# Moving the low half, a bank, the gates, an input copy and a residual sum in the group loop of a fused attention and expert kernel

**Profiler page.** How to read it: one execution, slowest core, us unless ns; L and a number is a source line. 1 busy time by engine, 2 the same in 40 slices (tenths; PEclk the granted TensorE clock), 3 DMA queues, 4 the chain that set the end, 5 groups by cost and what they waited for, 6 DMA issues and landing times.

```text
span 1196.6 us, 31570 instructions
## 1 busy us (share of the span) xinstructions
PE 1042.1 (87%) x10784; PEld 872.0 (73%) x10785; DVE 708.9 (59%) x1778; ACT 444.9 (37%) x924; POOL 387.7 (32%) x391
## 2 busy tenths in 40 slices
PE   4897888989899898998989762299999999999995
PEld 3786677777777777777767551288888888888884
DVE  1402386678777787777877645165555555555552
ACT  1364444344444444444444330133333333323331
POOL 3100122144333343334423344013333333333333
PEclk9899898999999999999999875599999999999998
DMA  8496031333133331333313368563433333333332
GB/s 296 131 335 227 10 115 37 114 141 135 62 111 114 141 132 58 114 118 141 132 49 121 112 238 301 156 178 53 57 52 46 51 52 53 49 53 48 49 53 27
DMA packets 110005, 133.53 MB, mean 112 GB/s; under 512 B 61232, under 2 KB 99184, under 8 KB 102416
## 3 DMA queue, kind: packets, MB, share of 16 engines
q1 hardware_dynamic: 90032, 108.58, 28.0%
q0 software_dynamic: 14496, 19.18, 9.5%
q10 hardware_dynamic: 5440, 5.28, 1.3%
HBM read 63.42 MB, written 59.36 MB: 103 GB/s over the span
## 4 chain that ended last, share of the span: by engine, by line
PE 46%; issue 24%; DVE 15%; DMA 8%; POOL 4%; SPq 1%; ACT 1%; POOLq 0%; DVEq 0%; ACTq 0%
PE bank L537 46%; DVE w_all L1201 4%; DMA w_all<-w_split 4%; DVE hid_s L1335 3%; DMA out<-ys,tails 2%; DVE w_all L1195 2%; POOL shift L462 1%; POOL rstd L467 1%; DMA rows_by_expert<-pad_row 1%; DVE w_all L1209 1%; DVE w_all L1221 1%; POOL rstd L454 1%; DVE w_all L1216 1%; DVE w_all L1191 1%; DVE w_all L1249 1%
## 5 line engine op out<-in xcount | busy, mean ns | idle before, releaser
L537 PE MATMUL bank<-w_all 32*128 32x64 f32 (+5 forms) x6016 | 447.9, 280 | 63.4 <-DVE base L1171 16.4
L537 PEld LDWEIGHTS bank<-w_all 32*128 32x128 f32 (+4 forms) x6016 | 354.0, 159 | 138.2 <-issue 62.0
L537 PE MATMUL bank<-sxt,w_all 128*128 128x256 f16 x1872 | 212.2, 274 | 37.0 <-DMA tails<-rows_by_expert 36.8
L1109 ACT ACTIVATE stage<-bank,b_all 128x256 f32<-128x256 f32 x312 | 130.7, 470 | 269.7 <-PE bank L537 268.6
L537 PEld LDWEIGHTS bank<-sxt,w_all 128*128 x1872 | 183.3, 98 | 59.9 <-issue 37.6
L537 PE MATMUL bank<-w_all,hid_s 128*128 x1872 | 210.8, 273 | 2.3 <-DVE hid_s L1468 0.8
L537 PEld LDWEIGHTS bank<-w_all,hid_s 128*128 128x128 f16 x1872 | 181.9, 98 | 26.4 <-issue 5.0
L526 POOL DMA_INDIRECT out<-ys,tails x78 | 128.0, 1641 | 34.5 <-issue 33.2
L1466 DVE CAST hid_s<-stage 128x512 f16<-128x512 f32 x156 | 67.3, 431 | 90.8 <-ACT stage L1109 85.9
L1468 DVE TENSOR_TENSOR hid_s<-stage,hid_s 128x512 f16<-128x512 f32 x156 | 108.3, 694 | 5.4
L449 POOL TENSOR_TENSOR pool_tick<-pool_tick 128x1 f32<-128x1 f32 x94 | 20.3, 215 | 267.5 <-DVE ys L1482 132.9
(11 more groups left out here) (158 smaller groups left out, 1045.9 us busy)
## 6 DMA issues: line engine op xcount, KB each, us to landing
stage<-fw SPq DMA_DIRECT2D x16, 1024.0 KB, 6.9
z_weights<-w_all SPq DMA_DIRECT2D x8, 2048.0 KB, 8.2
w_all<-z_weights SPq DMA_DIRECT2D x16, 1024.0 KB, 8.4
w_split<-hid_s SPq DMA_DIRECT2D x16, 1024.0 KB, 4.9
w_all<-w_split SPq DMA_DIRECT2D x8, 2048.0 KB, 8.8
w_all<-x_t SPq DMA_DIRECT2D x16, 256.0 KB, 2.9
out<-acc ACTq DMA_DIRECT2D x16, 256.0 KB, 2.1
sxt<-rows_by_expert SPq DMA_TRANSPOSE x156
```

The lines of the kernel that those rows point to most:

```text
L537: return nc.tensor.matmul(o, l, r, start=first, stop=last, skip_group_check=True)
L1109: last = A(hid[:, f, :], bank[n][:, (f % 2) * TB:(f % 2 + 1) * TB], ACT.Gelu_apprx_tanh, scale=1.0 / W_SCALE, bias=b1_all[:, bass.ds(e, 1) ...
```

**Starting point.**

| what | value |
|---|---|
| median time, 3 runs | 1199.04 us (1198.0 to 1206.77) |
| the profiled execution | 1198.33 us, its span 1196.6 us |
| TensorE matmul busy | 1042.1 us (87%) |
| VectorE busy | 708.9 us (59%) |
| ScalarE busy | 444.9 us (37%) |
| GpSimd busy | 387.7 us (32%) |
| one loop pass: from one low half on VectorE (start 436.34 us) to the next (473.70 us) | 37.36 us |

**Task.**

```python
x = x + attn(cond(x, cond_8))       # x: 64 sequences x 64 tokens x 256 features, fp32
z = cond2(x, cond_8)                # per-sequence weights: x @ w_bot[b] + bias
h = layernorm(z, ln1_g, ln1_b)
z = z + softmax_attention(h)        # 16 heads of 16 features, then @ Wo
m = layernorm(z, ln2_g, ln2_b)
probs = softmax(m @ Wg)             # 8 experts, the two best are kept, weights normed to sum 1
moe = sum_k wts[k] * (gelu(m @ W1[e_k] + b1) @ W2[e_k] + b2)
out = x + z + moe
```

**Change tried.** Seven edits in the group loop. The low half (`split_low`) moves from ahead of the masked scores to just after `keep_lora`, ahead of `keep_z2`. The transposes of the second norm go to PSUM bank 7 instead of bank 5, and the waits follow. The first six steps of `rank_rows` become `gates`, done ahead of `keep_x1t`; ScalarE's exponentials of the router come one place earlier. GpSimd copies the group's inputs `xt` to a new tile `x_keep`, after its four shifts of the pass before that group's `keep_x1t`, and the residual of `keep_x1t` reads the copy; the load of the next inputs now waits for that copy and for `y0_ready` instead of `x1t_kept`. The sum `acc + z` moves from VectorE (end of `finish_z2`) to GpSimd (`residual`, between the second and the first norm's powers).

```diff
         tick_s = sb("tick_s", [P, 2])
         pool_tick = sb("pool_tick", [P, 2])
+        x_keep = sb("x_keep", [P, CH, GT])
         stats = sb("stats", [P, 2, NT, 6])
         mv = sb("mv", [P, 2, NT, 2])
...
             def x_in(i):
 
-                sp.wait_ge(s["x1t_kept"], START + i)
+                sp.wait_ge(s["y0_ready"], START + i)
+                sp.wait_ge(s["x_copied"], START + i)
                 sp.dma_start(xt[:, :, :], x_t[:, :, bass.ds(i * GT, GT)]).then_inc(s["xt_in"], 16)
 
...
                 G.tensor_tensor(rstd[:, 1, :], var_e[:, 1, :], expo[:], ALU.pow).then_inc(s["rstd2_made"], 1)
 
+            def residual(i):
+
+                pool.wait_ge(s["z2_kept"], START + i + 1)
+                pool.wait_ge(s["x1_kept"], START + i + 1)
+                G.tensor_tensor(acc[:, :, :], acc[:, :, :], z[:, :, :], ALU.add).then_inc(s["acc_made"], 1)
+
+            def keep_x(i):
+
+                pool.wait_ge(s["xt_in"], START + i * 16 + 16)
+                pool.wait_ge(s["x1t_kept"], START + i)
+                G.tensor_tensor(x_keep[:, :, :], xt[:, :, :], scale_w[:, 1:2].unsqueeze(2).to_broadcast([P, CH, GT]), ALU.add).then_inc(s["x_copied"], 1)
+
             def expert_rows(i):
 
...
                                              in_=rows[:, t, :].bitcast(I32), in_offset=None).then_inc(s["scattered"], 16)
 
-            def groups(h, finish=True, send=True):
+            def groups(h, finish=True, send=True, more=True):
 
                 if finish:
                     second_norm(h - 1)
+                    residual(h - 1)
                 first_norm(h)
                 if send:
...
                     expert_rows(h - 1)
                 shifts(h)
+                if more:
+                    keep_x(h + 1)
 
 
...
             G.memset(v_pair[:], 0.0).then_inc(s["pairs_cleared"], 1)
             pool.wait_ge(s["pairs_cleared"], START + 1)
+            keep_x(0)
             groups(0, finish=False, send=False)
             groups(1, send=False)
-            with pool.Fori(2, NG) as h:
+            with pool.Fori(2, NG - 1) as h:
                 groups(h)
+            groups(NG - 1, more=False)
             second_norm(NG - 1)
+            residual(NG - 1)
             scatter(NG - 2)
             expert_rows(NG - 1)
...
             def first_norm(i):
                 wait("hn1_made", i * NT + NT)
-                wait("mt_kept", i)
                 to_features(bank[5], hn[:, 0, :, :]).then_inc(s["ht_ready"], 1)
 
             def softmax_operands(i):
                 wait("ht_kept", i + 1)
-                wait("ctxt_kept", i)
+                wait("mt_kept", i)
                 project(bank[7], fk_s, ht).then_inc(s["kb_ready"], 1)
                 wait("logits_kept", i)
...
             def second_norm(i):
                 wait("m_made", i + 1)
-                to_features(bank[5], m_tm).then_inc(s["mt_ready"], 1)
+                to_features(bank[7], m_tm).then_inc(s["mt_ready"], 1)
 
             def gating(i):
...
                 wait("mt_ready", i + 1)
                 wait("gate_ready", i)
-                nc.scalar.copy(mt[:, :, :], bank[5][:, :].rearrange("p (c t) -> p c t", c=CH)).then_inc(s["mt_kept"], 1)
+                nc.scalar.copy(mt[:, :, :], bank[7][:, :].rearrange("p (c t) -> p c t", c=CH)).then_inc(s["mt_kept"], 1)
 
             def router(i):
...
                     keep_y(i)
                 exponentials(h, 0)
-                exponentials(h, 1)
                 if finish:
                     router(g)
+                exponentials(h, 1)
                 exponentials(h, 2)
                 exponentials(h, 3)
...
                 wait("z_ready", i)
                 wait("x1_ready", i)
-                V.tensor_tensor(x1t[:, :, :], bank[2][:, :].rearrange("p (c t) -> p c t", c=CH), xt[:, :, :], ALU.add).then_inc(s["x1t_kept"], 1)
+                wait("x_copied", i + 1)
+                V.tensor_tensor(x1t[:, :, :], bank[2][:, :].rearrange("p (c t) -> p c t", c=CH), x_keep[:, :, :], ALU.add).then_inc(s["x1t_kept"], 1)
 
 
...
                                                  op0=ALU.mult, op1=ALU.add)
                 ins.then_inc(s["m_made"], 1)
-                wait("x1_kept", i + 1)
-                V.tensor_tensor(acc[:, :, :], acc[:, :, :], z[:, :, :], ALU.add).then_inc(s["acc_made"], 1)
 
             def route(i):
...
                                        op0=ALU.mult, op1=ALU.subtract).then_inc(s["split_made"], 1)
 
-            def rank_rows(i):
+            def gates(i):
                 def step(ins):
                     then(ins, "route_steps", i * ROUTE_STEPS)
...
                 step(V.tensor_reduce(two_sum[:, :], ex[:, :, :], AX_X, ALU.add))
                 step(V.reciprocal(two_sum[:, :], two_sum[:, :]))
+
+            def rank_rows(i):
+                def step(ins):
+                    then(ins, "route_steps", i * ROUTE_STEPS)
+
                 wait("scattered", i * (K * NT * 16))
                 V.tensor_tensor(rows[:, :, G_AT:ID_AT].bitcast(F32), ex[:, :, :], two_sum[:, :].unsqueeze(2).to_broadcast([P, NT, E]), ALU.mult)
...
                     keep_lora(i)
                 if finish:
+                    split_low(g)
                     keep_z2(g)
                     finish_z2(g)
...
                     for half in range(2):
                         V.memset(v_pair[half * T:half * T + T, :, :, PV + half:PV + half + 1], 1.0).then_inc(s["v_ones"], 1)
-                if finish:
-                    split_low(g)
                 if begin:
                     for r in range(NR):
...
                 if finish:
                     route(g)
+                    gates(g)
                 if begin:
                     keep_x1t(i)
...
             split_low(NG - 1)
             route(NG - 1)
+            gates(NG - 1)
             keep_ranks(NG - 1)
             rank_rows(NG - 1)
```

More of the change, by code:

```diff
@@ L241, in bass_adaln_attn_ffn @@
                  "qb_ready qb_kept kb_ready kb_kept kp_kept qp_kept vb_ready vb_kept smax_ready max_kept shift_made st_ready p_kept "
-                 "pv_ready ctx_kept ctxt_ready ctxt_kept wo_ready z2_kept acc_made mt_ready mt_kept gate_ready lg_made "
+                 "pv_ready ctx_kept ctxt_ready ctxt_kept wo_ready z2_kept acc_made x_copied mt_ready mt_kept gate_ready lg_made "
                  "logits_kept ex_made stage_in high_made split_made split_out m_made rows_made ranks_ready ranks_kept pos_made scattered acc_out "
```

**Predicted.** The prediction took TensorE as nearly always busy in the group loop, with only short waits to win. About -0.35 us a pass, or -5 us over 15 passes with the expert part unchanged, gave 1194 us (1182 to 1206 us).

**After the run.** Slower: a run takes 0.95% more time than it did.

| | time, median | lowest to highest | runs |
|---|---|---|---|
| kernel before | 1197.92 us | 1191.61 to 1206.77 | 8 |
| changed kernel | 1208.44 us | 1202.71 to 1211.64 | 8 |

The ratio is 1.0095, with a 95% interval of 1.0062 to 1.0128: the change costs about 1%. The profiled execution of the changed kernel took 1204.61 us, with a span of 1202.4 us.

The account below looks back on a forecast made before the run.

Parts of the forecast that it names:

- about 0.4 us of the wait for the masked scores comes back in each pass: TensorE's 0.55 us wait for masked scores: moving the 2.28 us low half from ahead of them returns about 0.4 us.
- the copy puts the load back to where it was: Next input load: GpSimd's copy after its four shifts takes about 1.2 us, turning the 0.4 us into a longer wait.
- the wait of 0.38 us for the context goes: TensorE's wait for VectorE's weighted context: gates done early let VectorE reach it sooner, so the 0.38 us goes.
- GpSimd's sum takes 1.2 us, or up to 2.1 us if VectorE holds it up: Sum moved from VectorE (0.69 us): about 1.2 us on GpSimd, up to 2.1 us if VectorE's normalising steps delay it.
- 0 to 0.3 us were forecast: VectorE's decays after z: no gain if GpSimd's sum is quick, start about 0.3 us later if it is slow.
- The sum of the pass: Group-loop pass of 37.36 us: -0.4 to -0.1 us, plus up to 0.3 us less if the input load lands sooner.

**Why the prediction was wrong.**

The forecast was 1194 us (1182 to 1206 us), a little faster; measured were 1208.44 us against 1197.92 us, slower by 0.95% (interval 0.62% to 1.28%).

**Where the falls come from.** TensorE's idle time lies in other places than before. Moving the second norm's transposes to another bank let the first norm's transposes start 0.3 to 0.4 us sooner, but the scores' start is set by VectorE's decays, so the same time came back there and that wait grew from 0.67 to 1.03 us. The kernel before with the bank move alone took 1207.04 us, ratio 1.0067 (1.0031 to 1.0104), with its undisturbed pass unchanged and 10 falls in eleven passes: the bank move is shown to be a source. The input load is a second one, less cleanly shown. Its wait grew from 0.56 to 0.89 us, because it is issued 0.51 us later behind the scores' start (11.55 against 11.04 us), and 5 of the 8 falls lie there. With the copy undone it grew to 1.35 us, the wait at the scores stayed 1.03 us, and there were 18 falls; but half of them lie at the scores, and the pass was 0.3 us longer too. With the load early and the bank move undone the kernel took 1190.28 us with six falls left, and most of what it won is its shorter pass of 36.51 us.

**That about 0.4 us of the wait for the masked scores comes back in each pass, as the low half leaves its place: this failed.** In eight of eleven passes the wait was 0.55 us, and it is 0.55 us in the changed kernel too. VectorE is free sooner and then sits idle for 2.22 us until TensorE's scores arrive; it starts masking 2.07 us behind the scores' start in both traces. The low half had filled a gap that was there anyway. In the other three passes the move did pay, by a path that the forecast didn't have: there GpSimd's low rows had held up the low half, which took 3.2 us instead of 2.28 us, and the wait was 1.4 us. These passes were 0.84 us longer and are gone, which makes 0.23 us a pass on average.

**That the copy puts the load back to where it was: the size was off.** The copy takes 1.04 us (1.2 us forecast), but the 0.4 us that was to pay for it didn't come in most passes, and the load is 0.51 us late. What the forecast also missed is that the early gates hold back the x1 sum: with the copy undone, the load went out 0.89 us later than before, and the kernel took 1225.83 us. The copy thus made part of the gates' harm good.

**That the wait of 0.38 us for the context goes: right, but it wasn't won.** The wait for the load, just ahead of it, grew by 0.33 us in the passes shown. In an undisturbed pass of the changed kernel the wait for the context isn't there, although the gates take longer than the forecast had them, with two 16-element steps of 0.97 and 0.96 us that take 0.17 us each in the kernel before.

**That GpSimd's sum takes 1.2 us, or up to 2.1 us if VectorE holds it up: right in size, wrong in who waits.** It takes 1.25 us, and VectorE's two normalising steps beside it take 1.73 us instead of 0.88 us. The decays start 7.56 us behind the start of the 24 matmuls ahead of them, instead of 7.50 us, so 0.06 us later; 0 to 0.3 us were forecast.

**The sum of the pass** was about -0.35 us, from -0.4 to -0.1 us and up to 0.3 us less. It came out at -0.08 us for the commonest pass, and at -0.31 us on average over the eleven (37.28 us without a fall, against 413.47 us for eleven). The average is near the forecast by luck, as most of it is the three long passes that are gone. So is the end result without the falls: the kernel with the filled waits took 0.44% less than the kernel before, 0.42% were forecast, but in the traces only 1.6 us of its gain lie in the eleven passes. The tail, which the forecast didn't price, is 4.75 us shorter in the changed kernel: the expert part's first matmul comes 108.6 us behind the last reciprocal instead of 113.1 us. The slabs of expert weights are loaded earlier there, as the low half is made earlier; that this is what shortens the tail is only argued.

**What to carry to other kernels.**

Before trading waits of an engine that is nearly always busy, ask where each wait will go: a move that shortens one wait while the chain is set by something else only puts the idle time elsewhere, and on TensorE that can cost more than the wait itself, through the clock (with the bank move alone 0.4 us of idle time went elsewhere in a pass, and the kernel took 0.67% longer). A pass whose length is unchanged isn't proof that a change is neutral; compare the granted clock, and all the passes one by one, not only their average or one pass that is taken for all: here the falls and the three passes with the low half held up both lie outside the commonest pass. Where work is put in front of a load's release (here the gates ahead of the sum, and the copy behind the shifts), follow that load to the matmul that needs it.

**What the runs showed of the hardware.**

- The clock isn't a matter of one wait's length alone. With 1.03 us at the scores and about 0.9 us for the load in every pass, five passes of the changed kernel saw no fall, four saw one and two saw two. With 0.73 us at the scores and no wait for the load, six of eleven passes saw one. With 0.67 and 0.55 us none did, and neither did the three passes of the kernel before in which the 0.55 us were 1.4 us; one such pass just ahead of the eleven did, at 212 us. In which pass it falls, and why 0.73 and 0.55 us bring falls where 0.67 and 1.4 us didn't, was not settled.
- Useless work can pay: some 2.0 us of filler matmuls in each pass of the changed kernel took it from 0.95% slower than the kernel before to 0.44% faster.
- VectorE and GpSimd block each other, and not by a share. A VectorE step of 16 elements took 0.97 us instead of 0.17 us beside a GpSimd shift of 1.04 us. Between GpSimd's low rows and VectorE's low half, which start within 0.25 us of each other in the kernel before, it is one or the other that pays: in eight of eleven passes the low rows took up to 3.3 us and the low half 2.28 us, in three the low rows took 1.12 us and the low half 3.2 us, and only then did TensorE wait longer. Once the low half had left, the low rows took 1.12 us. The Trainium skill, in "SBUF — State Buffer", section "SBUF: two separate sides", calls what the two engines share there "an exclusive lock"; the durations of both engines agree with that.
